# Row maxima and attention output kept in PSUM instead of two SBUF tiles

## The edit

The reductions of L573 write to columns 256 to 271 of bank 5, whose first half holds the fp16 transposes `p_q2T`, and the two instructions that make the shift rows read them there. The normalisation writes over its own input in bank 6, and the addition of L600 reads bank 6. TensorE waits, before it writes bank 6 again, for that addition in place of the normalisation. The tile for the maxima has no second buffer any more.

```diff
-        mx = ring("mx", [S, H])
-        att = ring("att", [S, H, DH])
+        p_mx = bank[5][:, S * NB // 2:S * NB // 2 + H]
             def maxima(b, par, i):
-                nc.vector.tensor_reduce(mx[par][:, max_row(i):H:NB], p_max[i % 2][:, :].rearrange("p (j s) -> p j s", s=S),
+                nc.vector.tensor_reduce(p_mx[:, max_row(i):H:NB], p_max[i % 2][:, :].rearrange("p (j s) -> p j s", s=S),
                                         AX_X, ALU.max).then_inc(max_read, 1)
             def shift_rows(b, par):
-                nc.vector.tensor_scalar(qst[par][:, :, 27], mx[par][:, :], -1.0 / MAX_STEP, None, ALU.mult).then_inc(mhi_ready, 1)
+                nc.vector.tensor_scalar(qst[par][:, :, 27], p_mx, -1.0 / MAX_STEP, None, ALU.mult).then_inc(mhi_ready, 1)
                 dve.wait_ge(mhi_ready, b + 1)
-                nc.vector.scalar_tensor_tensor(qst[par][:, :, 28], qst[par][:, :, 27], -MAX_STEP, mx[par][:, :],
+                nc.vector.scalar_tensor_tensor(qst[par][:, :, 28], qst[par][:, :, 27], -MAX_STEP, p_mx,
                                                ALU.mult, ALU.subtract).then_inc(q2_ready, 1)
             def attention(b, par):
-                nc.vector.tensor_tensor(att[par][:, :, :], p_pv[:, :, 0:DH],
+                nc.vector.tensor_tensor(p_pv[:, :, 0:DH], p_pv[:, :, 0:DH],
                                         rden[par][:, :].unsqueeze(2).to_broadcast([S, H, DH]), ALU.mult).then_inc(att_ready, 1)
             def add_attention(b, par):
-                nc.vector.scalar_tensor_tensor(x1s[par][:, :], att[par][:, :, :].rearrange("p h d -> p (h d)"), tg[:, 0:1],
-                                               xall[:, at(b)], ALU.mult, ALU.add).then_inc(x1_ready, 1)
+                nc.vector.scalar_tensor_tensor(heads(x1s[par][:, :]), p_pv[:, :, 0:DH], tg[:, 0:1],
+                                               heads(xall[:, at(b)]), ALU.mult, ALU.add).then_inc(x1_ready, 1)
             # TensorE, weighted_values
                     if not early(b, 1):
-                        pe.wait_ge(att_ready, b)
+                        pe.wait_ge(x1_ready, b)
```

## The program it belongs to

```
x   = x + tanh(g_xattn) * cross_attention(ctx, layernorm(x))    # 16 batches, 128 tokens, 16 heads of width 8
x   = x + tanh(g_ffn)   * moe(layernorm(x))                     # 16 experts, top 4 of 16
# attention, per batch and head (S = 128 keys):
logits  = Q @ K.T + b + mask
weights = softmax(logits)             # exp(logits - row maximum) / row sum
out     = weights @ V                 # 128 x 8 per head
```

## The kernel as it stood

| | before |
|---|---|
| median of 3 runs | 306.23 us (306.05 to 306.36) |
| the profiled execution: its own time | 305.87 us |
| its span | 304.1 us |
| PE busy | 241.3 us (79%) |
| DVE busy | 265.4 us (87%), 664 instructions |
| ACT busy | 209.9 us (69%) |
| POOL busy | 208.1 us (68%) |
| chain that ended last: DVE, PE, issue, POOL | 41%, 43%, 10%, 4% |
| DVE `mx` L573 on that chain | 10% |
| DVE `x1s` L600, `att` L592 on that chain | 3%, 2% |

### One profiled run, no edit

The page is one execution under the profiler, slowest core; times in us unless marked ns, Lnnn a source line. Parts: engine busy times, 40 slices in busy tenths (PEclk is TensorE's granted clock), DMA queues, the critical chain, the costliest instruction groups (busy, mean ns, idle before and its releaser), DMA issues.

```text
span 304.1 us, 6443 instructions
## 1 busy us (share of the span) xinstructions
PE 241.3 (79%) x2202; PEld 139.2 (46%) x2202; DVE 265.4 (87%) x664; ACT 209.9 (69%) x426; POOL 208.1 (68%) x252
## 2 busy tenths in 40 slices
PE   0557767777776777663689999999999999999992
PEld 0336555555555555452433434444444444444440
DVE  5678888898889998988699999989998999989990
ACT  3478889999898998862688885646565565555641
POOL 2988889999998999885637876544545545454551
PEclk9999999999999999999999999999999999999997
DMA  3559500000000000000000000001000000001001
GB/s 83 158 156 287 157 3 1 3 2 2 0 2 4 2 0 2 2 4 0 0 0 4 0 0 2 0 0 37 2 0 0 9 28 0 0 3 34 0 3 34
DMA packets 10448, 7.81 MB, mean 26 GB/s; under 512 B 1664, under 2 KB 9904, under 8 KB 10416
## 3 DMA queue, kind: packets, MB, share of 16 engines
q1 hardware_dynamic: 9840, 7.39, 8.5%
q10 hardware_dynamic: 576, 0.01, 0.1%
HBM read 6.35 MB, written 1.05 MB: 24 GB/s over the span
## 4 chain that ended last, share of the span: by engine, by line
PE 43%; DVE 41%; issue 10%; POOL 4%; DMA 1%; ACT 1%; POOLq 0%; DVEq 0%
PE bank L960 11%; PE bank L962 10%; DVE mx L573 10%; PE bank L961 10%; PE bank L983 3%; DVE bank L800 3%; DVE x1s L600 3%; DVE xn L627 3%; PE bank L854 3%; DVE gated L804 3%; DVE att L592 2%; DVE qst L582 1%; POOL sel L334 1%; DVE rden L588 1%; DVE kst L566 1%
## 5 line engine op out<-in xcount | busy, mean ns | idle before, releaser
L366 POOL TENSOR_TENSOR hidl<-hid,hidh 128x512 f16<-128x512 f32 x64 | 74.1, 1158 | 65.7 <-ACT hidh L494 65.7
L310 POOL TENSOR_TENSOR probl<-prob,probh 128x512 f16<-128x512 f32 x64 | 75.5, 1183 | 1.7 <-ACT prob L412 1.7
L508 ACT ACTIVATE silu<-bank,b1a 128x512 f32<-128x512 f32 x64 | 43.7, 683 | 40.4 <-PE bank L962 40.1
L800 DVE TENSOR_SCALAR bank<-bank,b1b 128x512 f32<-128x512 f32 x64 | 48.3, 754 | 6.0 <-PE bank L962 3.7
L960 PE MATMUL bank<-xh,w1h 128*128 128x512 f16 x128 | 49.4, 386 | 1.8 <-DVE hid L809 1.5
L961 PE MATMUL bank<-xh,w1l 128*128 128x512 f16 x128 | 49.3, 385 | 0.0
L962 PE MATMUL bank<-xl,w1h 128*128 128x512 f16 x128 | 49.3, 385 | 0.0
L494 ACT ACTIVATE hidh<-hid 128x512 f16<-128x512 f32 x64 | 40.2, 629 | 12.0 <-DVE hid L809 11.1
L412 ACT ACTIVATE probh<-bank 128x512 f16<-128x512 f32 x64 | 38.7, 605 | 11.7 <-PE bank L865 11.6
L809 DVE SCALAR_TENSOR_TENSOR hid<-bank,gated 128x512 f32<-128x512 f32 x64 | 44.2, 691 | 2.2
L573 DVE TENSOR_REDUCE mx<-bank 128x4 f32<-128x512 f32 x64 | 43.0, 679 | 1.8 <-PE bank L844 1.7
(11 more groups left out here) (124 smaller groups left out, 522.1 us busy)
## 6 DMA issues: line engine op xcount, KB each, us to landing
call<-in_ctx_dram SPq DMA_DIRECT2D x16, 128.0 KB, 2.1
w1f<-in_L_ffn_w_dram SPq DMA_DIRECT2D x1, 2048.0 KB, 10.0
xall<-in_x_dram SPq DMA_DIRECT2D x16, 64.0 KB, 2.1
out_dram<-outb SPq DMA_DIRECT2D x4, 256.0 KB, 2.3
b2r<-in_L_ffn_b_dram SPq DMA_DIRECT2D x2, 8.0 KB, 2.9
len_i<-in_itok_Bx_dram ACTq DMA_DIRECT2D x1, 8.0 KB, 3.1
kb<-in_L_xattn_b_dram ACTq DMA_DIRECT2D x1, 0.5 KB, 3.0
gx<-in_g_xattn_dram ACTq DMA_DIRECT2D x1, 0.5 KB, 4.0
```

The lines of the kernel that those rows point to most:

```text
L310: nc.gpsimd.tensor_tensor(probl[par][:, i, :, :], prob[par][:, i, :, :], probh[par][:, i, :, :], ALU.subtract).then_inc(lo_ready, 1)
L366: nc.gpsimd.tensor_tensor(hidl[e % HID_SLOTS][:, :], hid[e % 2][:, :], hidh[e % HID_SLOTS][:, :], ALU.subtract).then_inc(hidl_ready, 1)
L800: nc.vector.tensor_scalar(p_hb[par][:, :], p_hb[par][:, :], b1b[:, e:e + 1], W_SCALE * (1.0 - LIMIT), ALU.add, ALU.max).then_inc(lin_ready, 1)
```

## Timing with the edit

The kernel now needs 1.6% less time.

| | before | after |
|---|---|---|
| median | 306.17 us (4 runs, 306.05 to 306.36) | 301.18 us (4 runs, 301.14 to 301.41) |
| ratio | | 0.9838 (95% interval 0.9821 to 0.9855) |
| span of the profiled execution | 304.1 us | 299.6 us |
| DVE busy | 265.4 us | 261.1 us |
| POOL busy | 208.1 us | 207.9 us |

The account below looks back on a forecast made before the run. The prediction took the attention phase to be bound by DVE, hardly idle but mutually held with POOL at `qf`. Terms: -1.4 us for holds removed, +0.2 us for PSUM costs, sum -1.2 us, giving 305.0 us, between 303.0 and 307.3.

Parts of the forecast that it names:

- That `x1s` would no longer be held: Attention phase: with one input in PSUM the addition expects no hold; mean 575 ns against 352 undisturbed, up to 3.6 us of DVE time.
- That DVE time gained or lost just ahead of `qf`: Attention steps: DVE and POOL hold each other at `qf`, mostly swallowing such gains or losses, up to about half a microsecond per step.
- Scaled by that, 3.6 us of stretch is worth about 1.4 us: Attention phase: one held step took 8.1 us instead of 7.7, losing 0.4 us per 1 us stretch; 3.6 us gives about 1.4.
- The sum: First phase: -1.4 us from the freed addition plus 0.2 us of added PSUM cost, -1.2 us in all.
- The cost of writing to PSUM: 64 reductions ending in PSUM, 10 ns more each, 0.6 us in all, mostly hidden ahead of `qf`; 0.2 us counted.
- The way to the other side: PSUM reductions and dependent reads cost 60 ns more each, 3.8 us, half reaching the end, hold moves on: 307.5 us; slower: 0.26.

## Afterwards

### Why the prediction had the side right and the size wrong

**The main cause of the measured outcome.** The addition that makes `x1s` had two 128x128 inputs in SBUF. When it came while GpSimd was subtracting `probl`, an instruction of 0.35 us took up to 1.33 us; that befell 5 of 16 batches. With one input in PSUM it takes 0.35 us in every batch. With the normalisation and this addition working in PSUM and the maxima left in SBUF the kernel took 302.09 us against 306.07, a gain of 3.98 us, where the whole change gives 4.99; with only the read of that addition moved, 302.03 us. In the trace of the former the five batches gave 3.16 us, the ordinary steps, one batch each, 0.50 us (7.63 us each for 7.69), and the token variances of batch 14, held for less time, 0.35 us.

The cleanest pair of rows is one of the same moment in two kernels, timelines of GpSimd (POOL) and VectorE (DVE). With only the maxima in PSUM:

```profile
29.31 1.15 POOL L310 TENSOR_TENSOR probl<-prob,probh 128x512 f16<-128x512 f32 x1
29.57 1.04 DVE L600 SCALAR_TENSOR_TENSOR x1s<-att,tg,xall 128x128 f32<-128x128 f32 x1
```

With the whole change:

```profile
29.31 1.16 POOL L309 TENSOR_TENSOR probl<-prob,probh 128x512 f16<-128x512 f32 x1
29.58 0.35 DVE L599 SCALAR_TENSOR_TENSOR x1s<-bank,tg,xall 128x128 f32<-128x128 f32 x1
```

The subtraction starts at 29.31 us in both, the addition at 29.57 and 29.58, and it is 1.04 or 0.35 us long by the place of one input. The Trainium skill, "SBUF — State Buffer", section "Who interferes with whom", says that a VectorE instruction with two SBUF inputs contends with a GpSimd one that reads SBUF, and one with at most one SBUF input, outside the 2-port modes, does not. The two pairs agree for this addition.

**That `x1s` would no longer be held: right.** 575 ns in the mean became 351.

**That DVE time gained or lost just ahead of `qf`, the query preparation, is swallowed in an ordinary step: right.** There `qf` ends 0.08 or 0.09 us after GpSimd's subtraction, whenever it starts. With the addition done twice, 4.3 us more work for DVE, the step stayed at 7.66 us and the kernel took 302.25 us against 301.18.

**"Scaled by that, 3.6 us of stretch is worth about 1.4 us": this step failed.** The price of a hold on the addition was taken as 0.4 us for each microsecond, from one held batch whose following step took 8.1 us where ordinary ones take 7.7. The five held additions stretched by 0.72 + 0.98 + 0.82 + 0.23 + 0.83 = 3.58 us, and gave back 0.62 + 0.61 + 0.82 + 0.27 + 0.82 = 3.14 us, read from the start of the token variances in each batch: 0.88 us for each microsecond. Two errors made the price. First, the step was compared with an ordinary one, but it starts late and catches up: the same step without the hold takes 97.71 - 90.16 = 7.55 us, so that hold cost 8.14 - 7.55 = 0.59 us, not 0.4. The swallowing covers only what `qf` would have waited in that same step without the hold. In an ordinary step of the changed kernel `qf` is 0.78 us long, against 0.33 undisturbed. In the two held batches that have a `qf` it is shorter (timelines of DVE, before and then after):

```profile
39.14 0.33 DVE L559 TENSOR_SCALAR qf<-xall,mv,rs 128x128 f32<-128x128 f32 x1
...
93.54 0.33 DVE L559 TENSOR_SCALAR qf<-xall,mv,rs 128x128 f32<-128x128 f32 x1
```

```profile
37.42 0.40 DVE L558 TENSOR_SCALAR qf<-xall,mv,rs 128x128 f32<-128x128 f32 x1
...
90.76 0.67 DVE L558 TENSOR_SCALAR qf<-xall,mv,rs 128x128 f32<-128x128 f32 x1
```

So 0.07 and 0.34 us were absorbed, which leaves 0.65 of 0.72 us and 0.64 of 0.98 us; measured were 0.62 and 0.61. Second, three of the five holds (123.01, 130.90 and 136.03 us) stand in the last batches, where the query work has ended and there is no `qf` behind the addition; they were worth 0.82, 0.27 and 0.82 us, all that they had stretched (0.82, 0.23 and 0.83).

**The sum had no term for the shift row.** The instruction that makes the second shift row also had two SBUF inputs (`qst` and the maxima), and the prediction priced only what writing the maxima would cost. It was held once, 1.10 us instead of 0.23, just behind a first shift row that took 0.42 us instead of 0.20. Moving the maxima did not remove that hold: in the changed kernel the next instruction with two SBUF inputs (`vst`, which prepares the values) is held in its place, 1.19 us at 27.49. The gain is that TensorE's transpose waits for the shift row and not for `vst`: it now runs beside the hold, and the copy behind it (`q2T`) starts at 28.64 us, right after `vst`, instead of at 29.42 after 0.42 us of waiting. In the kernel whose additions can no longer be held, moving the maxima as well brought 302.09 - 301.18 = 0.91 us, uncertain by about 0.1 us, as the two were measured on two occasions. Alone it brought next to nothing (305.91 us against 306.07, ratio 0.9993, interval 0.9983 to 1.0002): DVE then reached the addition of the same batch while the next subtraction ran, and 1.04 us were lost there. So the two halves give 0.16 and 3.98 us apart and 4.99 us together.

**The cost of writing to PSUM: right in size.** Forecast were 10 ns for each reduction; it is 8 (679 to 687), and 8 for the normalisation (291 to 299). With everything but the maxima moved the ordinary step is 7.63 us, with them 7.66. The steps are still shorter than the 7.69 of before, which fits that GpSimd's subtraction that begins while `x1s` runs takes 1.15 us where it took 1.21; the same row is 1.22 us with only the maxima moved.

**The way to the other side** (60 ns more for each reduction, 307.5 us) did not come about. Its other condition, that a hold moves to the next instruction, did, once, near 27 us.

What was not isolated: no kernel removed GpSimd's subtraction, so its side of the hold rests on the times at which held instructions end; TensorE's later use of bank 6 came with every move of the addition's read and was not tried alone; and the last 0.34 us, at the token variances of batch 14 (0.76 us before, 0.43 after), were read from the traces only.

### What to carry to other kernels

Look for a DVE instruction whose largest duration is several times its smallest, and lay the held ones beside GpSimd's timeline. If both of its large inputs are in SBUF and one comes from PSUM anyway, read it there: 0.22 us in the mean per instruction were gained for 8 ns. Price a hold by what its place can absorb (here 0.07 and 0.34 us ahead of `qf` in the two held full steps, nothing in the last batches), compare the step with the same step and not with its neighbours, and expect that removing one hold may hand it to the next instruction with two SBUF inputs.

### What the runs showed of the hardware that was not expected

- A held 128x128 addition ends 0.14 or 0.15 us after GpSimd's subtraction (five cases, the clearest 37.60 + 1.15 against 37.83 + 1.07). Smaller held instructions end closer to it: the 128x16 second shift row 0.08 us after (27.61 + 1.10 against 26.37 + 2.26), the 128x2 token variances 0.01 us after (137.85 + 0.76 against 137.45 + 1.15).
- Not only instructions with two large SBUF inputs lengthen: the first shift row, with the maxima as its one input tile, took 0.42 us at 27.16 beside the subtractions and 0.20 us at the median; read from PSUM, in the same place, it took 0.23 us. `qf`, with one 128x128 input, takes 0.78 us beside a subtraction and 0.33 without.
- The held one need not have started later in the records: the `x1s` of 1.33 us starts at 91.97, 0.03 us ahead of the subtraction at 92.00.
- GpSimd was hurt little where DVE came first: `x1s` ran from 76.47 to 76.82 us, the subtraction began at 76.62 and took 1.21 us, only 0.06 more than the 1.15 beside an `x1s` with an input in PSUM.
- Read from PSUM or from SBUF, the 128x128 addition takes the same time, 351 and 352 ns. So does the 128x16 second shift row, 224 and 228 ns at the median. The first shift row does not: 228 ns from PSUM, 202 from SBUF.
- Reductions that put four values per partition into PSUM take 687 ns, 8 more than into SBUF.
